# Routed attention with one copy of its queries: products over 64 and 50 rows instead of 114 rows half filled with zeros

## The diff under test

Queries are held once, in `q4`, laid out as `k4`. Each product of either pass takes as both operands only the rows of its head: 64 rows from partition 0, or 50 rows from partition 64. A build of queries and a shift are one DVE operation over 114 rows instead of one over 64 and one over 50. The two memsets on GpSimd that zeroed the other head's rows go.

```diff
-        q_even, o = place("q_even", o, [T, 4, SP], FR)
-        q_odd = nc.alloc_sbuf_tensor_at("q_odd", [T, 4, SP], FR, offset=nc.lookup_mloc(rings).addr)
-        q_head = (q_even, q_odd)
+        q4, o = place("q4", o, [128, 4, SP], FR)
         head_rows = (slice(0, 64), slice(64, T))
...
-                        nc.gpsimd.memset(v2[:, :, :, K1:K1 + 1], 1.0)
-                    if t == LOOKS_IN + 4:
-                        pool.wait_ge(wnorm_ready, t - 1)
-                        link(nc.gpsimd.memset(q_even[head_rows[1], :, :].bitcast(FP32), 0.0))
-                    if t == LOOKS_IN + 5:
-                        nc.gpsimd.memset(q_odd[head_rows[0], :, :].bitcast(FP32), 0.0).then_inc(pads_zero, 1)
-                        pool.wait_ge(pads_zero, 1)
+                        nc.gpsimd.memset(v2[:, :, :, K1:K1 + 1], 1.0).then_inc(pads_zero, 1)
...
-                    for dst, rows in zip(q_head, head_rows) if kind == "q" else [(k4, slice(0, T))]:
-                        last = nc.vector.scalar_tensor_tensor(
-                            dst[rows, g, part], qk_high[rows, "qk".index(kind), part].bitcast(FP32), sign[rows, :],
-                            ps[rows, i % BUILD_BANKS * BANK:i % BUILD_BANKS * BANK + CH], ALU.mult, ALU.add)
-                    last.then_inc(build_read, 1)
+                    nc.vector.scalar_tensor_tensor(
+                        (q4 if kind == "q" else k4)[0:T, g, part], qk_high[0:T, "qk".index(kind), part].bitcast(FP32),
+                        sign[0:T, :], ps[0:T, i % BUILD_BANKS * BANK:i % BUILD_BANKS * BANK + CH],
+                        ALU.mult, ALU.add).then_inc(build_read, 1)
...
-                    for q, rows in zip(q_head, head_rows):
-                        last = nc.vector.tensor_tensor(q[rows, n, part], bank[rows, 0:CH],
-                                                       q[rows, n, part].bitcast(FP32), ALU.add)
-                    last.then_inc(ring_read, 1)
+                    nc.vector.tensor_tensor(q4[0:T, n, part], bank[0:T, 0:CH], q4[0:T, n, part].bitcast(FP32),
+                                            ALU.add).then_inc(ring_read, 1)
...
                     g, t, j = n // (2 * NT), n // 2 % NT, n % 2
-                    last = mm(bank[0:T, 0:CH], q_head[j][:, g, T * t:T * (t + 1)], k4[0:T, g, CH * c:CH * (c + 1)])
+                    rows = head_rows[j]
+                    last = mm(bank[0:T, 0:CH], q4[rows, g, T * t:T * (t + 1)], k4[rows, g, CH * c:CH * (c + 1)])
...
-                                last = mm(ps[0:kk, at:at + CH], k4[0:T, g, T * kt:T * kt + kk],
-                                          q_head[j][:, g, CH * c:CH * (c + 1)])
+                                rows = head_rows[j]
+                                last = mm(ps[0:kk, at:at + CH], k4[rows, g, T * kt:T * kt + kk],
+                                          q4[rows, g, CH * c:CH * (c + 1)])
```

## What the kernel has to compute

```python
def gqa(x, wq, wk, wv, wo, n_kv):
    q = (x @ wq).reshape(B, S, N_HEADS, D_K).transpose(0, 2, 1, 3)
    k = (x @ wk).reshape(B, S, n_kv, D_K).transpose(0, 2, 1, 3)
    v = (x @ wv).reshape(B, S, n_kv, D_K).transpose(0, 2, 1, 3)
    k = jnp.repeat(k, groups, axis=1); v = jnp.repeat(v, groups, axis=1)
    scores = jnp.einsum('bhqd,bhkd->bhqk', q, k) / jnp.sqrt(jnp.float32(D_K))
    attn = jax.nn.softmax(scores, axis=-1)
    out = jnp.einsum('bhqk,bhkd->bhqd', attn, v)
    return out.transpose(0, 2, 1, 3).reshape(B, S, D_MODEL) @ wo
```

## The kernel as it stood

| | before |
|---|---|
| three runs, us | 1122.24, 1125.78, 1169.02; median 1125.78 |
| profiled execution, us | 1123.63 |
| its span, slowest core, us | 1121.8 (cores 1117.0 to 1121.8) |
| mean granted TensorE clock of the cores | 0.910 to 0.915 |
| PE, PEld, DVE, ACT, POOL busy, share of the span | 85%, 63%, 74%, 62%, 18% |
| routed attention, from its first build to its last sum | about 905 to 1116 us of the span |

### Its profile

The page is one execution under the profiler, slowest core; times in us unless marked ns, Lnnn a source line. Parts: engine busy times, 40 slices in busy tenths (PEclk is TensorE's granted clock), DMA queues, the critical chain, the costliest instruction groups (busy, mean ns, idle before and its releaser), DMA issues. The chain is left out here.

```text
span 1121.8 us, 17218 instructions; the slowest of 8 cores (1117.0 to 1121.8 us)
## 1 busy us (share of the span) xinstructions
PE 949.5 (85%) x5316; PEld 705.1 (63%) x5316; DVE 826.2 (74%) x3498; ACT 699.0 (62%) x1106; POOL 202.8 (18%) x296
## 2 busy tenths in 40 slices
PE   2689999999989999998989889884666377999986
PEld 1568887878767777776767667652445234555554
DVE  0455555667996889978998998768996578777751
ACT  0278888789978888888878876832223140554453
POOL 0000000002323224223333332332561000000000
PEclk9889999999999999999999998996778577888888
DMA  4332111111121121111111111000000100000000
GB/s 103 87 87 65 39 26 26 26 43 34 37 66 45 45 63 27 26 26 26 27 26 26 27 25 26 1 1 1 1 1 10 19 1 0 1 1 1 1 7 13
DMA packets 40697, 31.23 MB, mean 28 GB/s; under 512 B 16579, under 2 KB 40222, under 8 KB 40606
## 3 DMA queue, kind: packets, MB, share of 16 engines
q1 hardware_dynamic: 39302, 29.02, 11.5%
q10 hardware_dynamic: 1304, 1.11, 0.4%
HBM read 4.36 MB, written 0.52 MB: 4 GB/s over the span
## 5 line engine op out<-in xcount | busy, mean ns | idle before, releaser
L1635 PE MATMUL ps<-pt_whole,v_all 114*128 114x342 f32 x864 | 277.0, 457 | 0.0
L1635 PEld LDWEIGHTS ps<-pt_whole,v_all 114*128 114x128 f32 x864 | 160.8, 193 | 66.7 <-issue 3.3
L1292 DVE CUSTOM_DVE_ANT_0 rings<-rings 114x1025 f32<-114x1025 f32 x144 | 183.0, 1271 | 5.0
L782 ACT ACTIVATE rings<-ps 114x1026 f32<-114x1026 f32 (+1 forms) x146 | 149.8, 1026 | 54.8 <-PE ps L1635 29.0
L782 ACT ACTIVATE pt_whole<-ps 114x1026 f32<-114x1026 f32 x144 | 148.1, 1028 | 49.9 <-PE ps L1883 47.3
L922 ACT ACTIVATE rings<-rings,rowmax 114x1025 f32<-114x1025 f32 x144 | 166.1, 1154 | 18.1 <-DVE rowmax L1292 17.9
L1883 PEld LDWEIGHTS ps<-ident,rings 114*114 114x114 f32 x1296 | 137.2, 135 | 37.2 <-issue 21.7
L1883 PE MATMUL ps<-ident,rings 114*114 114x114 f32 x1296 | 150.2, 261 | 0.0
L1021 ACT ACTIVATE big<-ps 114x684 f32<-114x684 f32 (+1 forms) x108 | 75.5, 739 | 101.4 <-PE ps L1635 100.1
L1289 DVE TENSOR_SCALAR rings<-rings 114x1025 f32<-114x1025 f32 x144 | 102.4, 711 | 43.8 <-ACT rings L782 29.2
L1573 DVE TENSOR_REDUCE stage<-ps 114x1 f32<-114x342 f32 (+1 forms) x216 | 99.0, 507 | 34.3 <-PE ps L1635 34.1
(11 more groups left out here) (272 smaller groups left out, 1517.4 us busy)
## 6 DMA issues: line engine op xcount, KB each, us to landing
q_high<-pair_high SPq DMA_DIRECT2D x96, 85.5 KB, 2.1
q_rest<-pair_rest SPq DMA_DIRECT2D x96, 85.5 KB, 2.2
k_all<-pair_high SPq DMA_DIRECT2D x48, 85.5 KB, 2.1
k_all<-pair_rest SPq DMA_DIRECT2D x48, 85.5 KB, 2.2
base<-in_position_table SPq DMA_DIRECT2D x1, 513.0 KB
w_vo<-in_L_attn_Wv ACTq DMA_DIRECT2D x1, 512.0 KB
w_o<-in_L_attn_Wo ACTq DMA_DIRECT2D x1, 512.0 KB
routes<-in_L_ffn_W_q SPq DMA_DIRECT2D x2, 256.0 KB
```

Of the source, the lines that this page charges most:

```text
L782: return nc.scalar.activation(dst, src, ACT.Copy)
L1292: nc.vector.tensor_tensor_reduce(out=mring[:, s % 3, 0:SEQ], in0=ring[:, s % 2, 0:SEQ], in1=mring[:, s % 3, 0:SEQ], scale=-1.0 / math.sqrt ...
L1635: return nc.tensor.matmul(out_, lhsT, rhs, start=start, stop=stop)
```

## Timing with the edit

The edit cost 2.1% of the run time.

The changed kernel takes 1147.9 us (1147.43, 1147.86, 1147.89 and 1148.53) against 1121.6 to 1125.8 before: 1.0212 of the time before, 95% interval 1.0191 to 1.0233. It is 24 us slower. (Runs in which one die was disturbed are left out throughout, as the 1169.02 us of before and two of the changed kernel, 1189.58 and 1229.95 us.)

What follows compares the result with a forecast made beforehand. Routed attention's second pass was taken as bound by DVE at full clock, by PE at the low clock after shifts. Shifts 6, builds 3 and overlap 7 sum to 16 us off 1124 to 1126: 1111 us with waits, range 1098 to 1126.

Steps and rivals of the forecast that it cites:

- Products keep their columns, so each costs as much as before: In routed attention each product's cost stays unchanged, unless the two heads' products, on disjoint rows, run beside each other.
- the strongest way to the other side: Routed attention: with half its rows idle PE gets low clock throughout, ending near 1140 us; slower by over 2% 0.08.
- Two heads side by side: Second-pass pairs overlap, saving 0.57 us a step for two or three steps after each of six borders: 7 us.
- Builds: In the query builds twelve DVE operations of 0.58 us go, 7 us of work, counted as 3 us gained.
- Shifts: At each of six stage borders two DVE operations of 0.52 us replace four: 6 us gained.
- these low stretches: After each pair of shifts the granted clock is 0.51 for some 7 us, and there PE is the limit.
- GpSimd: Zeroing on GpSimd ends long before it is needed, so removing it gains 0.

## Afterwards

### Why the prediction was wrong

Forecast was 1111 us, a gain; measured is a loss of 24 us.

- **Main cause.** TensorE's clock. With products over 64 or 50 rows of the array it is granted 1.2 GHz (0.50) from 925 to 1100 us without a break, with products over 114 rows 0.86 to 0.88 on average before, and 1.00 with the merged shifts. Two kernels whose instructions differ only in the rows each product contracts over, 114 or 64, all in series, took 1097.4 and 1185.7 us, at clock 1.00 and 0.50. It goes with the rows a product names, not with how busy PE is or what the rows hold: PE was shown as busy for 49.4 of 50 us at the low clock; with 114 rows the average was 0.86 from 1000 to 1050 us both with zeros in half of them (before) and with none (1119.5 us); and 66 rows kept it low as 64 did (1172.7 us). The Trainium skill, "TensorE: Matmul & The Clock Gate", Part 1, has the low clock as the default state, which activity releases, and names how busy the engine is as what is watched. Here PE stayed at the low level though the profile has it busy throughout, so by these runs the rows of the products count beside the busy time.
- **What stays open of it.** Narrow products did not bring the clock down at once. In the changed kernel it rose to 1.00 after twelve products over 128 rows and stayed there from 1101 to 1109 us with products over 64 and 50 rows, until the next border. With half of the products over 114 rows it was 1.00 in some stages and 0.50 in others (first pass full, 1160.4 us), or 0.50 throughout (second pass full, 1214.7 us). What decides between these, no run here shows.
- **The failed step.** "Products keep their columns, so each costs as much as before". They cost as much at the same clock: 0.285 us apart at the low one, before and after. But the sum put down nothing for the clock, which it took to be unchanged; it fell to 0.50 throughout, and five stages took 28.7 us more. The case of a low clock throughout was in the prediction as the strongest way to the other side, priced at 1140 us, with a chance of 8% for all that is slower by over 2%. Its mechanism is what happened, as far as the clock goes. Its step of 3.1 us is what the trace has from one values to the next, 3.09 us. What was short are the waits and the transposes and sums between the steps: a stage of nine steps takes 33.8 us, 3.76 a step (before 27.2, or 3.02).
- **Two heads side by side.** Expected of the second-pass pairs, and so it is; neighbours of different passes on disjoint rows, which the prediction had as serial for the most part, run side by side too. With both heads on the same rows the kernel took 1185.7 us, with disjoint rows 1147.9, so the overlap gives 38 us. That is more than the 7 us forecast, because PE at the low clock is the limit nearly everywhere and no longer only after borders: a step there went from 3.85 to 3.09 us. The Trainium skill, "TensorE: Matmul & The Clock Gate", Part 3, says that products whose rows lie in different row groups run at the same time; the trace agrees, with a pair done in 0.63 us, the time of one. It does not make up for the 88 us between products over 114 and over 64 rows.
- **How much of the 88 us is clock.** Most of it: at the low clock a step takes 3.85 us with products over 64, 66 or 114 rows alike. With 66 rows instead of 64 the kernel took 1172.7 us, 75 more than with 114. Of the 13 us between them, 1 us a stage is what the changes to the sums and transposes, over 114 or 128 rows, and back cost more with 64 rows, and 7 us lie in the last stage, where the clock came back on some cores and not on others.
- **Builds.** Forecast 3 us; the stretch from the first build to the first first-pass product went from 23.0 to 18.4 us, a gain of 4.6 us.
- **Shifts.** Forecast 6 us, the DVE time alone. In the changed kernel, at the low clock, TensorE's wait at a border went from 1.92 to 0.61 us at most borders, some 8 us over six. With full rows, merging them took the kernel from 1119.5 to 1097.4 us, 22 us: the shorter wait at each border of two stages keeps the clock from falling to 0.50 there, where it stayed for 3 to 13 us before. The prediction had named these low stretches and priced only the work in them, and not that the wait made them.
- **GpSimd.** Taken as nothing. With the memsets gone, the builds merged, full rows and the shifts as before, the kernel takes 1119.5 us, 0.9960 to 0.9986 of before: there is no room in those 3 us for a cost of theirs beside the builds.

The account: merged DVE work with the clock it saves, 26 us off (1097.4); 64 rows instead of 114 in each product, 88 us on (1185.7); two heads side by side, 38 us off (1147.9).

### What to carry to other kernels

Narrowing a product to the rows that hold data does not make it shorter, and can cost the clock of all that runs on TensorE around it: look at the granted clock of the stretch first, and put a price on both levels for every step before counting what overlap brings. Zeros in the operand were the cheaper padding here. If products on half of the rows are used, count each change of kind; keeping those of one kind together was not tried here. A short wait of TensorE can cost several times its length when it is long enough for the clock to fall, so the gain to look for in this kernel is the shorter wait at the borders, with the products left as wide as they were; a kernel that has both and computes the same was not tried.

### What the runs showed of the hardware

- With the same instructions, order and columns, products over 64 or 66 rows went with a clock of 0.50 for 150 us and more; those over 114 rows with 1.00 for 100 us. With half of the products of each kind it went both ways in one run: 1.00 from 1000 to 1040 us, 0.50 from 1050 to 1100 us.
- The clock came back from 0.50 right after twelve products over 128 rows, and then stayed at 1.00 from 1101 to 1109 us with products over 64 and 50 rows.
- At the low clock eight products of 342 columns and a values took 3.85 us with 64, 66 or 114 rows in series, and 3.09 us with 64 and 50 rows side by side.
- A change between a product over 114 rows and one over 64 or 50 took 0.34 us start to start at the full clock instead of 0.16, and 0.56 instead of 0.285 at the low one. Around a group of products over 128 rows, 64 rows cost 0.35 us more than 66 did.
- 1.04 us more of DVE work at a border of two stages (TensorE waited 1.92 us instead of 0.75) made the clock fall to 0.51 or 0.52 for some 7 us; without it, it stayed at 1.00 at four borders.
